# Norms moved into the layers' blocks, weight fold moved, and product-key factors cut on two engines

## What was changed

The blocks that only normalise go, except the first layer's. A class makes the same instructions inside the block of each of the seven other layers, with the layer's own PSUM banks as room for the transposes. The fold moves from the start of the product-key layer to the end of the layer before it. In the product-key rounds the cut by one scalar-tensor-tensor instruction per head becomes one comparison per side on VectorE and one product per side on GpSimd; the clamp of the threshold at zero becomes eight zeros beside the pairs; GpSimd's subtraction is split by side, and the weighing moves behind the comparisons. The clearing of the spread blocks moves from VectorE to GpSimd.

```diff
+class RowNorm:
+
+    ON_ACT = (3, 7, 11)
+
+    def __init__(self, nc, m, new_semaphore, tag, xn, banks, away, rms_gain=None):
+        self.nc, self.m, self.xn, self.banks, self.away, self.rms_gain = nc, m, xn, banks, away, rms_gain
+        self.row_stats = RowStats(nc, m, new_semaphore, tag + "_norm")
...
+        m = self.m
+        for b in range(B):
+            if b in self.ON_ACT:
+                continue
+            if b == RowStats.KNOWN:
+                dve.wait_ge(self.rstd_made, 1)
+            self.nc.vector.tensor_scalar(self.xn[:, b, :], m["x"][:, b, :], m["row_mean_var"][:, b, 0:1],
+                                         m["row_rstd"][:, b:b + 1], ALU.subtract, ALU.mult).then_inc(self.xn_made, 1)
+
+    def pe(self, pe, i):
...
+        for b in range(4 * i, 4 * i + 4):
+            if b in self.ON_ACT:
+                pe.wait_ge(self.xn_made_act, self.on_act(b) + 1)
+            else:
+                pe.wait_ge(self.xn_made, b + 1 - self.on_act(b))
+            self.nc.tensor.transpose(self.banks[i][:, b % 4, :], self.xn[:, b, :], self.m["identity"][:, :]) \
+                .then_inc(self.xn_flipped, 1)
+
+    def normalise_on_act(self, b):
...
+        m = self.m
+        self.nc.scalar.activation(self.xn[:, b, :], m["x"][:, b, :], ACT.Identity, scale=m["row_rstd"][:, b:b + 1],
+                                  bias=self.away[:, b:b + 1]).then_inc(self.xn_made_act, 1)
+
+    def act(self, act, i):
+        if i == 0:
+            act.wait_ge(self.away_made, 2)
+            self.normalise_on_act(3)
...
+        act.wait_ge(self.xn_flipped, 4 * i + 4)
+        out, flipped = self.m["xnT"][:, 4 * i:4 * i + 4, :], self.banks[i]
+        if self.rms_gain is None:
+            ins = self.nc.scalar.copy(out, flipped)
+        else:
+            ins = self.nc.scalar.activation(out, flipped, ACT.Copy, scale=self.rms_gain[:, 0:1])
+        ins.then_inc(self.xnT_stored, 1)
+        if i == 0:
+            self.normalise_on_act(11)
+
+
+def first_layernorm(nc, m, tag, meanwhile):
 
     x, xnT, identity = m["x"], m["xnT"], m["identity"]
```

The layers call these parts at the start of their own work; the last layer (gated_lora), for example:

```diff
-            for b in range(B):
-                ins = mm(gate_ps[:, b, 0:E], xnT[:, b, :], w["gate"][:, :], start=True, stop=True)
+            for i in range(NCH + 1):
+                if i < NCH:
+                    norm.pe(pe, i)
+                if i:
+                    norm.wait_stored(pe, i - 1)
+                    for b in range(4 * i - 4, 4 * i):
+                        ins = mm(gate_ps[:, b, 0:E], xnT[:, b, :], w["gate"][:, :], start=True, stop=True)
             ins.then_inc(gated, 1)
             for i in range(NCH):
                 for q in range(4):
```

The fold at its new place, at the end of two_attentions (TensorE, then ScalarE):

```diff
                     product("fc", a, c, [(quarter(q), hid[c][:, q, :], w["fc2_w"][:, :]) for q in range(4)])
+            counts.wait_freed(pe, (1, NCH - 1), 0)
+            bank = counts.bank((1, NCH - 1)).rearrange("p a s -> p (a s)")
+            for k in range(16):
+                ins = mm(bank[:, 32 * k:32 * k + 32], fold_of["w_q"][:, k, :], fold_of["keys"][:, k, :],
+                         start=True, stop=True)
...
                     work.wait_filled(act, use, 0)
                     work.free(A.activation(hid[c][:, :, :], work.bank(use)[:, :, :], ACT.Relu, bias=w["fc1_b"][:, 0:1]), use)
+            act.wait_ge(fold_made, 1)
+            A.copy(m["fold"][:, :], counts.bank((1, NCH - 1)).rearrange("p a s -> p (a s)"))
```

The product-key layer:

```diff
-            use = ("fold", 0, 0)
-            for h in range(H):
-                for j in range(2):
-                    ins = mm(bank(use).rearrange("p a s -> p (a s)")[:, (2 * h + j) * K:(2 * h + j) * K + K],
-                             w["w_q"][:, 2 * h + j, :], w["keys"][:, 2 * h + j, :], start=True, stop=True)
-            fill(ins, use)
+            norm.pe(pe, 0)
+            norm.pe(pe, 1)
             score(0)
+            norm.pe(pe, 2)
+            norm.pe(pe, 3)
             score(1)
             for c in range(KK):
                 hide(0, c)
...
+            norm.pool(pool)
+            nc.gpsimd.memset(pairs[:, :, 28:36], 0.0).then_inc(zeroed, 1)
+            nc.gpsimd.memset(blocks[:, :, :, :], 0.0).then_inc(zeroed, 1)
...
                 pool.wait_ge(parts_made, b + 1)
                 TT(factors[:, 0, :, 2 * K:4 * K].rearrange("p h (f k) -> p h f k", k=K),
                    wide(others[:, :, :]), each(top[:, :, 1, 0:2]), ALU.add).then_inc(sums_made, 1)
-                hot, second = both(0, 2 * K, K), both(K, 3 * K, K)
-                TT(second, second, hot, ALU.subtract).then_inc(split_made, 1)
+                for n, side in enumerate((1, 0)):
+                    hot = factors[:, side, :, 2 * K * side:2 * K * side + K]
+                    second = factors[:, side, :, 2 * K * side + K:2 * K * side + 2 * K]
+                    TT(second, second, hot, ALU.subtract).then_inc(split_made, 1)
+                    value = factors[:, side, :, 2 * K * (1 - side):2 * K * (1 - side) + 2 * K]
+                    pool.wait_ge(kept_made, 2 * b + n + 1)
+                    TT(value, value, kept[:, side, :, :], ALU.mult).then_inc(cut_made, 1)
...
             def threshold(b):
                 dve.wait_ge(pairs_made, 2 * b + 2)
+                if b == 0:
+                    dve.wait_ge(zeroed, 1)
                 for h in range(H):
                     ins = V.max(best[:, h, :], pairs[:, h, :])
                 ins.then_inc(best_made, 1)
                 dve.wait_ge(best_made, b + 1)
-                own(V.tensor_scalar(least[:, :, :], best[:, :, 7:8], 0.0, None, ALU.max))
-
-            def cut(b):
-                dve.wait_ge(sums_made, 2 * b + 2)
-                summed = both(2 * K, 0, 2 * K)
-                for h in range(H):
-                    ins = V.scalar_tensor_tensor(summed[:, :, h, :], summed[:, :, h, :], least[:, h, :], summed[:, :, h, :],
-                                                 ALU.is_ge, ALU.mult)
-                own(ins)
+
+            def compare(b):
+                for n, side in enumerate((1, 0)):
+                    dve.wait_ge(sums_made, 2 * b + n + 1)
+                    value = factors[:, side, :, 2 * K * (1 - side):2 * K * (1 - side) + 2 * K]
+                    V.tensor_tensor(kept[:, side, :, :], value, best[:, :, 7:8].broadcast_to([P, H, 2 * K]), ALU.is_ge) \
+                        .then_inc(kept_made, 1)
 
             def turn(b):
-                dve.wait_ge(split_made, b + 1)
+                dve.wait_ge(split_made, 2 * b + 1)
+                dve.wait_ge(cut_made, 2 * b + 1)
                 if b:
                     dve.wait_ge(blocks_made, 4 * b)
                 V.transpose(right_t.rearrange("p t k -> p k t"),
                             factors[:, 1].rearrange("p h (f k) -> p k h f", k=K)).then_inc(right_turned, 1)
+                dve.wait_ge(split_made, 2 * b + 2)
+                dve.wait_ge(cut_made, 2 * b + 2)
                 if b >= 2:
                     dve.wait_ge(given_made, b - 1)
                 V.transpose(left_t[b % 2].rearrange("p t k -> p k t"),
...
-            V.memset(blocks[:, :, :, :], 0.0).then_inc(blocks_zeroed, 1)
+            norm.dve(dve)
             for i in ROUNDS:
                 if exists(i):
                     tops(i)
                     parts(i)
+                if exists(i):
+                    threshold(i)
+                    compare(i)
                 if exists(i - 2):
                     weigh(i - 2)
                 if exists(i):
-                    threshold(i)
-                    cut(i)
                     turn(i)
```

More of the change, by code:

```diff
@@ L143, in sem @@
             return new_semaphore(f"{tag}_{name}")
[L145 to L149, removed]
+        xn = ctx.enter_context(nc.sbuf_tensor(f"{tag}_xn", [P, B, D], F32))
         flipped = [ctx.enter_context(nc.psum_tensor(f"{tag}_flipped{i}", [P, 4, S], F32)) for i in range(NCH)]
@@ L175, in _ @@
         @block.gpsimd
         def _(pool):
[L177 to L185, removed]
+            for n, (first, last) in enumerate(halves):
+                pool.wait_ge(row_stats.combined, last)
+                row_stats.scale(pool, first, last, step=n + 1).then_inc(rstd_made, 1)
@@ L189, in _ @@
             for b in range(B):
[L190 to L193, removed]
+                pe.wait_ge(xn_made, b + 1)
                 nc.tensor.transpose(flipped[b // 4][:, b % 4, :], xn[:, b, :], identity[:, :]).then_inc(xn_flipped, 1)
@@ L259, in cross_attention @@
         o_flipped, flat_stored, out_made, added = sem("o_flipped"), sem("flat_stored"), sem("out_made"), sem("added")
-        row_stats = RowStats(nc, m, new_semaphore, tag)
+        row_stats, norm = RowStats(nc, m, new_semaphore, tag), None
+        if first is None:
+            norm = RowNorm(nc, m, new_semaphore, tag, probs[0].rearrange("p g j t s -> p (g j t) s"),
+                           [o_ps[0][:, :, :], o_ps[1][:, :, :]] +
+                           [scores2[:, g].rearrange("p j t s -> p (j t) s") for g in range(2)], sb("away", [P, B]))
```

(58 more changed lines are left out.)

143 lines of the change are left out of this document (86 added, 57 removed).

## The program it belongs to

```python
x = x + _L2_ffn_ref(_layernorm(x, axis=-1), ...)

def _layernorm(x, axis=-1, eps=1e-05):
    m = jnp.mean(x, axis=axis, keepdims=True)
    v = jnp.var(x, axis=axis, keepdims=True)
    return (x - m) / jnp.sqrt(v + eps)

def _L2_ffn_ref(x, w_q, keys, expert_down, expert_up, norm_w):     # H = 8 heads, K = 8, NKEYS = 32
    xn = _rmsnorm(x, norm_w)
    q = (xn @ w_q.T).reshape(b, t, H, 2, DK)
    sim1 = jnp.einsum('bthd,hkd->bthk', q[..., 0, :], keys[:, :, 0, :])
    sim2 = jnp.einsum('bthd,hkd->bthk', q[..., 1, :], keys[:, :, 1, :])
    s1, i1 = jax.lax.top_k(sim1, K)
    s2, i2 = jax.lax.top_k(sim2, K)
    all_sc = (s1[..., :, None] + s2[..., None, :]).reshape(b, t, H, K * K)
    fs, pk = jax.lax.top_k(all_sc, K)
    fi = jnp.take_along_axis(all_idx, pk, axis=-1)
    hidden = jax.nn.gelu(jnp.einsum('btd,bthkd->bthk', xn, expert_down[fi]), approximate=False)
    hidden = hidden * jax.nn.relu(fs)
    return jnp.einsum('bthk,bthkd->btd', hidden, expert_up[fi])
```

## Where the time went without the edit

| | before |
|---|---|
| median of three runs | 1262.26 us |
| profiled execution, its time | 1265.29 us |
| profiled execution, its span | 1263.6 us |
| granted TensorE clock, mean | 0.865 of full speed |
| TensorE matmul busy | 983.3 us (78%) |
| VectorE busy | 747.0 us (59%) |
| ScalarE busy | 572.8 us (45%) |
| GpSimd busy | 334.1 us (26%) |

### One profiled run, no edit

How to read it: one execution, slowest core, us unless ns; L and a number is a source line. 1 busy time by engine, 2 the same in 40 slices (tenths; PEclk the granted TensorE clock), 3 DMA queues, 4 the chain that set the end, 5 groups by cost and what they waited for, 6 DMA issues and landing times. The chain is left out here.

```text
span 1263.6 us, 26820 instructions
## 1 busy us (share of the span) xinstructions
PE 983.3 (78%) x10825; PEld 643.6 (51%) x10825; DVE 747.0 (59%) x2057; ACT 572.8 (45%) x935; POOL 334.1 (26%) x368
## 2 busy tenths in 40 slices
PE   4998789998999869986970818974657745689986
PEld 2677434333334336774760816753446635446666
DVE  3477677555456544534652332476999999336652
ACT  3365465454454435542640504673445443336541
POOL 4220200000000105773015552453332323213340
PEclk9699899999999978996985867886878887789998
DMA  6000000000000000003300311000000000000000
GB/s 256 1 2 3 17 1 1 0 1 0 1 0 1 1 1 2 3 3 142 129 2 33 103 52 67 1 1 1 2 1 3 3 1 3 2 1 2 2 2 34
DMA packets 14714, 27.78 MB, mean 22 GB/s; under 512 B 1024, under 2 KB 12416, under 8 KB 13696
## 3 DMA queue, kind: packets, MB, share of 16 engines
q1 hardware_dynamic: 13568, 23.97, 5.2%
q0 software_dynamic: 1024, 2.10, 0.6%
HBM read 20.17 MB, written 5.90 MB: 21 GB/s over the span
## 5 line engine op out<-in xcount | busy, mean ns | idle before, releaser
L1206 PE MATMUL l0f_ctl<-l1f_in,l0f_in 128*128 128x512 f32 x320 | 145.5, 598 | 0.0
L481 DVE TENSOR_REDUCE l_neg_max<-l_scores 128x8 f32<-128x1024 f32 x64 | 78.4, 1224 | 90.2 <-PE l_scores L343 89.3
L2388 ACT COPY l2f_blocks_sb<-l2f_right_t_sb 32x1024 f32<-32x1024 f32 x64 | 66.8, 1044 | 96.3 <-DVE l2f_right_t_sb L2505 95.1
L444 ACT ACTIVATE l_probs<-l_scores 128x1024 f32<-128x1024 f32 x64 | 65.5, 1023 | 82.8 <-PE l_scores L349 82.7
L1206 PEld LDWEIGHTS l0f_ctl<-l1f_in,l0f_in 128*128 128x128 f32 x320 | 61.4, 192 | 71.0 <-issue 69.7
L128 POOL TENSOR_SCALAR row_var_eps<-row_mean_var 128x12 f32<-128x12 f32 (+2 forms) x16 | 4.0, 250 | 350.7 <-DVE row_mean_var L123 350.0
L343 PE MATMUL l_scores<-l_k_heads,l_q_all 32*128 32x256 f32 x512 | 80.2, 433 | 8.1 <-ACT l_probs L444 3.4
L349 PE MATMUL l_scores<-l_q_all,l_k_heads 32*128 32x128 f32 x1024 | 76.9, 290 | 1.5 <-ACT l_probs L444 1.5
L600 POOL TENSOR_TENSOR l_sim_squares<-l_sim_exps 128x1024 f32<-128x1024 f32 x32 | 60.6, 1892 | 28.3 <-ACT l_sim_exps L714 28.3
L2298 PE MATMUL l2f_sim_ps<-l1f_in,xnT 128*128 128x512 f32 x32 | 27.8, 971 | 50.9 <-DVE l1f_in L2473 50.1
L744 DVE TENSOR_REDUCE l_sim_neg_max<-l_sim_scores 128x8 f32<-128x1024 f32 x32 | 39.2, 1224 | 46.9 <-PE l_sim_scores L642 46.9
(11 more groups left out here) (420 smaller groups left out, 2493.4 us busy)
## 6 DMA issues: line engine op xcount, KB each, us to landing
l1f_in<-in_l1f SPq DMA_DIRECT2D x1, 4580.0 KB, 14.8
l0f_in<-in_l0f SPq DMA_DIRECT2D x1, 2302.5 KB, 8.8
l1f_in<-in_l2u SPq DMA_DIRECT2D x1, 2048.0 KB, 7.5
sorted_rows<-first_in SPq DMA_DIRECT2D x1, 1856.0 KB, 10.4
l0f_in<-in_l2f SPq DMA_DIRECT2D x1, 1792.5 KB, 19.4
l1f_sorted<-sorted_rows SPq DMA_DIRECT2D x7, 256.0 KB, 4.6
expert_rows<-l1f_y SPq DMA_DIRECT2D x7, 256.0 KB, 2.2
x_in<-in_x SPq DMA_DIRECT2D x1, 1024.0 KB, 4.8
```

The lines of the kernel that those rows point to most:

```text
L444: nc.scalar.activation(probs[c % 2][:, 2 * pair:2 * pair + 2], scores2[:, :, :, :, :], ACT.Exp, scale=SCORE_SCALE).then_inc(exp_done, 1)
L481: V.tensor_reduce(out, scores1[:, :, :, :, :].rearrange("p g j t s -> p (g j) t s"), AX.X, ALU.max, negate=True).then_inc(max_taken, 1)
L1206: return nc.tensor.matmul(out, lhs, rhs, start=start, stop=stop)
L2388: A.copy(blocks[rows, :, u, :], right_t[rows, :, :]).then_inc(blocks_made, 1)
```

## Timing with the edit

The kernel now needs 1.5% less time.

| | before | after |
|---|---|---|
| median | 1261.74 us (4 runs) | 1242.86 us (4 runs, 1240.86 to 1244.29) |
| profiled execution, its time | 1265.29 us | 1240.86 us |
| profiled execution, its span | 1263.6 us | 1238.9 us |
| VectorE busy | 747.0 us | 741.6 us |
| GpSimd busy | 334.1 us | 393.8 us |

The ratio of after to before is 0.9848, with a 95% interval of 0.9802 to 0.9893. The kernel is faster by 18.9 us, less than half of the 42 us forecast, and outside the range.

A forecast was written before the change was run, and what follows sets the result against it. VectorE was taken to bound the product-key rounds. Rounds 22 us, start of the product-key layer 8 us and six other norms 12 us sum to 42 us saved, so 1220 us, range 1206 to 1237 us.

The forecast's parts named there:

- The sixteen product-key rounds: Product-key layer: each round 1.4 us shorter after 0.1 us off for handshakes, 22 us in sixteen rounds.
- VectorE bounds the product-key rounds: Product-key rounds: VectorE shows next to no idle time and has 1.5 us less to do in a round.
- A comparison costs 0.69 us: Product-key rounds: two 128x512 comparisons replace the cut, priced like the kernel's existing ones, 1.37 us for both.
- GpSimd just fits, four operations of 3.8 us: Product-key rounds: two half subtractions and two products, 3.8 us, end about when VectorE reaches the transpositions.
- The way to a slower kernel: Product-key rounds: GpSimd's operations double beside VectorE's transpositions, 3.8 us wait a round, 61 us lost, 1281 us; slower: chance 0.06.
- The start of the product-key layer gives 8 us: Start of that layer: fold's matmuls moved into the layer before, plus the copy and the barrier, save about 8 us.
- The six other norms give 12 us: Six other moved norms: each loses a barrier of about 1 us and overlaps the layer's first work, 2 us each.

## Looking back

### Why the forecast had the direction right and the size wrong

**The main cause.** The change gained 18.9 us (1261.74 to 1242.86 us) where 42 us were forecast, chiefly because GpSimd's new work, put beside VectorE, holds VectorE up. The sixteen product-key rounds gave 8.3 us where 22 us were forecast. They took 195.6 us before the change and 187.3 us after it; with GpSimd's subtractions and products left out of them they took 173.4 us, and the kernel 1225.64 us. So 13.9 of the 22.2 us that VectorE was spared were given back, 8.5 us of them because its comparisons lasted longer. With the large clearings moved off the norms of two layers, the kernel took 1235.57 us. Both together, 17.2 us and 7.3 us off 1242.86 us, would by these medians be near 1218 us, where the forecast stood at 1220 us. That is an estimate: the two were not run together, and in the profiles of those two kernels the first layer, which neither touches, was 6.6 and 4.2 us shorter than in that of the changed kernel.

**VectorE bounds the product-key rounds: right.** It was busy 192.6 of 195.6 us there before and 181.8 of 187.3 us after.

**A comparison costs 0.69 us: wrong, and the step that failed.** The price came from a comparison of the same shape that reads one operand from PSUM. The new ones read both from SBUF, and GpSimd reads SBUF at the same time; they cost 1.03 us each, 1.99 us a round instead of 1.37 us. The same instruction repeated where GpSimd rests took 0.67 us, so the operation itself was priced rightly and the company it keeps was not. The Trainium skill, SBUF — State Buffer, section "Who interferes with whom", says that a VectorE instruction with two SBUF inputs contends with a GpSimd instruction that reads SBUF, and calls the shared ports an exclusive lock. The trace agrees: in one round of the changed kernel GpSimd's subtraction, VectorE's second comparison and GpSimd's product end at 905.37, 905.92 and 907.05 us, one after the other.

**GpSimd just fits, four operations of 3.8 us: too little by nearly a third.** The two subtractions and two products of a round took 2 x 1.50 + 2 x 0.95 = 4.9 us, since the first subtraction and the first product (1.16 and 1.71 us) stand beside the comparisons, while the second ones (0.72 and 1.28 us) do not. The right product then ended at the moment when the weighing ended, so VectorE was left without slack there but, the first two rounds aside (1.2 us each), also without a long wait: 3.7 us in all sixteen.

**The way to a slower kernel: wrong place.** The forecast named as the main danger that GpSimd's operations might take twice as long while VectorE transposes beside them. Beside the transpositions they ran at full speed (1.28 us for a product). It was the comparisons that slowed them, and were slowed.

**The start of the product-key layer gives 8 us: 6.1 us.** The fold went into the idle end of the layer before as said. But the clearing of 3.51 us that had been VectorE's now ran on GpSimd beside the norm, and one normalising instruction of 0.34 us lasted 3.88 us. With the clearing held back behind the norm no instruction of the norm took more than 0.35 us, though the rounds began only 1.2 us earlier for it. The same section of that page of the Trainium skill counts VectorE's tensor-scalar among the operations that can run in a mode with two ports, in which GpSimd and VectorE block each other for whole instructions. The instruction that ended 0.08 us after the clearing agrees; it is recorded as begun 0.28 us before it, so which of the two was issued first is not shown.

**The six other norms give 12 us: right in sum, by luck.** In the profiles of before and after they gave 13.1 us, but between 7.4 us gained (second attention) and 3.8 us lost (first feed-forward layer). In two profiles of other kernels with the same norms, one with the comparisons made twice and one with GpSimd's products left out, the same six layers gave 8.8 and 9.7 us; the third attentions took 106.7 and 106.8 us there, as much as before the change, and not 103.7 us. So the sum is not firm to 4 us, though the loss of the first feed-forward layer was there in these profiles too (2.6 and 2.5 us). In the first feed-forward layer a clearing held one instruction of the norm for 2.08 us, and the granted clock was 0.69 in the stretch from 14 to 21 us after the norm's start, where it had been 0.95 before; with the clearing held back it was 1.00, and the layer's loss was gone (315.5 and 316.3 us in two runs, 316.8 us before). Norms of two other layers are held up too: thirteen instructions took 6.1 us in the third attentions and 4.2 us in the fourth attention, instead of 3.4 us; what that costs was not tried. In the last layer the interleaved norm won nothing: its gate scores were complete 10.9 us after the norm's start in both kernels, at a granted clock of 0.80 in that layer before and 0.74 after. Its 1.0 us of loss is not firm either, as the same layer took 34.4 us with the comparisons made twice. With the old cut (VectorE's clamp and eight scalar-tensor-tensor instructions a round) put back and the norms and the fold changed alone the kernel took 1248.71 us, 12.6 us less than before, where 20 us had been forecast for these parts together.

### What to carry to other kernels

When work is moved from VectorE to GpSimd, price it by rows in which both engines run side by side with the operands in the same memories, not by each engine's own row: here the same comparison cost 0.67 us alone and 1.03 us in company, and GpSimd's product 1.28 and 1.71 us. Look at what stands beside what in the timeline, and put GpSimd's SBUF work beside VectorE instructions that were seen to bear it: here those with a PSUM operand and the transpositions. A single tensor operand was no safeguard, as the norm's instruction (one tensor, two scalars a row) was held up for 3.5 us. When two blocks become one, see which clearings now run beside the new first instructions.

### What the runs showed of the hardware

- VectorE and GpSimd took turns by whole instructions: in one round of the changed kernel, GpSimd's subtraction, VectorE's second comparison and GpSimd's product end 0.57, 0.55 and 1.13 us after the instruction ahead of them on the other engine; alone they take 0.72, 0.67 and 1.28 us.
- A GpSimd clearing of 128x4096 (3.51 us), which only writes, held a VectorE tensor-scalar of 128x128 for 3.88 us; VectorE's comparison with a PSUM operand stayed at 0.69 us beside GpSimd's sums, and these at 1.06 us.
- The first layer moved by 7 us between profiles without being changed: the layer behind it began at 129.1 us and at 131.8 us in two runs of the kernel with the clearings held back, at 129.5 us with GpSimd's products left out, and at 136.0 us in the changed kernel. The granted clock moved with it: from 40 to 60 us it was 0.84 where that layer began at 131.8 us, 1.00 where it began at 129.5 us, and 0.70 in the changed kernel.
